# Maxima subtracted from two score tiles by one set of four 32-row products

### Which function is being tuned?

```python
x = x + xattn(layernorm(x), ctx, ctx, Wq, bq, Wk, bk, Wv, bv)     # 64 keys
# then, with x of shape (2, 1024, 256), H = 8 heads of DH = 64:
x = layernorm(x)
s = sigmoid(x @ Ws)
vals, idx = top_k(s, 3)
scores = zeros_like(s).at[bi, ti, idx].set(vals)
q = (x @ Wq).reshape(b, t, H, DH).transpose(0, 2, 1, 3)
kv = (x @ Wkv).reshape(b, t, 2, H, DH).transpose(2, 0, 3, 1, 4)
attn = softmax(einsum('bhid,bhjd->bhij', q * DH ** -0.5, k))
out = einsum('bhij,bhjd->bhid', attn, v)
proj = einsum('bhtd,hde->bhte', out, Wo) + bo[None, :, None, :]
return x_before + einsum('bhte,bth->bte', proj, scores)
```

### Which lines change?

The change does the following. One set of four 32-row products takes the maxima off both tiles of a pair: for the even tile they are added to its scores, for the odd tile they are written first and the scores are added afterwards. So `less_max` runs only at even tiles and waits until both buffers are free; the odd tile waits for nothing. The maxima lie in four rows instead of two, set by four transfers. The maxima are turned by a product with a rounded identity instead of a transpose. The order moves: `max_pair` of steps 5 and 7 comes after the score tile, the first value products at step 5 instead of 4, the denominators at step 3 instead of 1 (not in the last unit), `keep_o_lo` at the end of a unit's work on VectorE, and `weigh` at the twelfth maximum instead of the tenth.

```diff
--- before.py
+++ after.py
@@ -39,6 +39,7 @@
 
     ND = 4
     QUAD = 4
+    QR = P // QUAD
     DW = P // ND
     NS = 3
     assert B == 2 and C == CC * P and B * KEYS == P and 2 * DH == P and U * NT == P and NT == 8
@@ -59,6 +60,7 @@
 
 
         ident = sb("ident", [P, P])
+        ident_r = sb("ident_r", [P, P], F32R)
         ones_row = sb("ones_row", [1, P])
         zero = sb("zero", [P, 1])
 
@@ -73,6 +75,7 @@
         PARTS = (("qk_hi", [P, NH, HALF]), ("qk_lo", [P, NH, HALF]), ("k_hi", [P, HALF]), ("k_lo", [P, HALF]))
         stacks0, stacks1 = ([sb(f"{n}{s}", shape, F32R) for n, shape in PARTS] for s in range(2))
 
+
         minus = sb("minus", [P, P], F32R)
         max_rows = [sb(f"max_rows{s}", [P, HALF], F32R) for s in range(2)]
         v_raw = [sb(f"v_raw{s}", [P, NT, DH]) for s in range(NS)]
@@ -82,7 +85,7 @@
         bo_st = sb("bo_st", [P, 2, C], F32R)
         gate_st = sb("gate_st", [P, G // QUAD, P], F32R)
         row_max = sb("row_max", [P, NH, NT // 2, NH])
-        top_max = sb("top_max", [P, NH, NT // 2])
+        top_max = sb("top_max", [P, NH, NT // 2], F32R)
 
         den = sb("den", [WR, WL])
         rden = sb("rden", [WR, WL])
@@ -378,8 +381,9 @@
             def set_max(v):
 
                 sp.wait_ge(max_kept, v + 1)
-                for g in range(NH):
-                    sp.dma_start(max_rows[v % 2][g * DH:g * DH + 1, :].bitcast(F32).rearrange("a (t p) -> a t p", p=P),
+                for q in range(QUAD):
+                    g = q // 2
+                    sp.dma_start(max_rows[v % 2][q * QR:q * QR + 1, :].bitcast(F32).rearrange("a (t p) -> a t p", p=P),
                                  max_turn[g * NT // 2:(g + 1) * NT // 2, :].bitcast(F32)).then_inc(max_set, 16)
 
             def fetch_xT(b):
@@ -470,12 +474,13 @@
 
             nc.gpsimd.memset(ones[:, :], 1.0).then_inc(consts_done, 1)
             pool.wait_ge(consts_done, 3)
+            nc.gpsimd.tensor_copy(ident_r[:, :], ident[:, :]).then_inc(consts_done, 1)
             for s in range(2):
                 nc.gpsimd.memset(max_rows[s][:, :].bitcast(F32), 0.0).then_inc(ones_set, 1)
             nc.gpsimd.memset(minus[:, :].bitcast(F32), 0.0).then_inc(ones_set, 1)
             pool.wait_ge(ones_set, 3)
-            for g in range(NH):
-                nc.gpsimd.memset(minus[g * DH:g * DH + 1, :].bitcast(F32), -1.0).then_inc(ones_set, 1)
+            for q in range(QUAD):
+                nc.gpsimd.memset(minus[q * QR:q * QR + 1, :].bitcast(F32), -1.0).then_inc(ones_set, 1)
 
             def round_to(dst, src):
 
@@ -510,7 +515,7 @@
                 pool.dma_start(v_d[b, :, :, t * DH:(t + 2) * DH].rearrange("h p n -> p h n"),
                                v_stage[:, r % STAGES].rearrange("p h t d -> p h (t d)")).then_inc(v_stored[r % STAGES], 16)
 
-            pool.wait_ge(ones_set, 5)
+            pool.wait_ge(ones_set, 7)
             nc.gpsimd.memset(bo_raw[:, :, :], 0.0).then_inc(bo_cleared, 1)
             split_wqk(0)
 
@@ -759,7 +764,7 @@
                     exp_tile(NT * u + t)
                     if u == U - 1 and t < 4:
                         split_wo_hi(t)
-                    if t == 2 and u:
+                    if t == (3 if u + 1 < U else 2) and u:
                         keep_den(u - 1)
                     if t == 5 and u == U - 1:
                         keep_o_hi(u - 1)
@@ -1022,9 +1027,7 @@
             for u in range(U - 1):
                 for m in range(NH * NT):
                     find_max(u + 1, m)
-                    if m == 3 and u > 1:
-                        keep_o_lo(u - 2)
-                    if m == 9 and u:
+                    if m == 11 and u:
                         weigh(u - 1)
                 join_max(u + 1)
                 for half in range(NH):
@@ -1032,6 +1035,8 @@
                         keep_lo(u + 2, half)
                 if u:
                     scale_o(u - 1)
+                if u > 1:
+                    keep_o_lo(u - 2)
             for t in range(NT):
                 if t:
                     add_last(t)
@@ -1206,8 +1211,10 @@
             def turn_max(v):
 
                 pe.wait_ge(max_joined, v + 1)
-                pe.transpose(psM[0:NT, 0:P], top_max[:, :, :].rearrange("p h t -> p (h t)"),
-                             ident[:, :]).then_inc(max_turned, 1)
+                if v == 0:
+                    pe.wait_ge(consts_done, 4)
+                pe.matmul(psM[0:NT, 0:P], top_max[:, :, :].rearrange("p h t -> p (h t)"), ident_r[:, :],
+                          start=True, stop=True).then_inc(max_turned, 1)
 
 
             def logit_chunk(c):
@@ -1297,13 +1304,16 @@
 
             def score_tile(u, t):
 
+
                 n, s, (half, tile) = NT * u + t, u % NS, divmod(t, NT // 2)
                 view = slice(tile * P, (tile + 1) * P)
-                if n >= 2:
-
-                    pe.wait_ge(exp_done, n - 1)
-                else:
-                    pe.wait_ge(v_kept, G - 2 + 2 * n)
+                odd = n % 2
+                if not odd:
+                    if n >= 2:
+
+                        pe.wait_ge(exp_done, n - 1)
+                    else:
+                        pe.wait_ge(v_kept, G - 2)
                 if t == 0:
                     pe.wait_ge(lo_kept, NH * (u + 1))
                 if tile == 0:
@@ -1312,20 +1322,30 @@
                     keys = (qk_lo, k_lo) if term == 2 else (qk_hi, k_hi)
                     queries = qk_lo if term == 1 else qk_hi
                     for g in range(NH):
-                        pe.matmul(unit_half(psS[:, n % 2, :], g), keys_of(*keys, s, g, half)[:, view], queries[s][rows(g), g, :],
-                                  start=(term == 0), stop=False)
+                        mm = pe.matmul(unit_half(psS[:, odd, :], g), keys_of(*keys, s, g, half)[:, view], queries[s][rows(g), g, :],
+                                       start=(term == 0 and not odd), stop=(term == 2 and bool(odd)))
+                if odd:
+                    mm.then_inc(scores_done, 1)
 
             def less_max(u, t):
 
                 n = NT * u + t
                 if t == 0:
 
-                    pe.wait_ge(ones_set, 5)
-                    pe.wait_ge(max_set, 32 * (u + 1))
-                for g in range(NH):
-                    mm = pe.matmul(unit_half(psS[:, n % 2, :], g), minus[rows(g), :], max_rows[u % 2][rows(g), :],
-                                   start=False, stop=True)
-                mm.then_inc(scores_done, 1)
+                    pe.wait_ge(ones_set, 7)
+                    pe.wait_ge(max_set, 64 * (u + 1))
+                if n:
+
+                    pe.wait_ge(exp_done, n)
+                else:
+                    pe.wait_ge(v_kept, G)
+                for odd in range(2):
+                    for g in range(NH):
+                        q = slice((2 * g + odd) * QR, (2 * g + odd + 1) * QR)
+                        mm = pe.matmul(unit_half(psS[:, odd, :], g), minus[q, :], max_rows[u % 2][q, :],
+                                       start=bool(odd), stop=not odd)
+                    if not odd:
+                        mm.then_inc(scores_done, 1)
 
             def pv_tile(u, t):
 
@@ -1377,13 +1397,18 @@
 
             for u in range(U):
                 for t in range(NT):
-                    if u + 1 < U:
+                    if u + 1 < U and t < 5:
+                        max_pair(u + 1, t)
+                    if u + 1 < U and t == 6:
                         max_pair(u + 1, t)
                     score_tile(u, t)
-                    less_max(u, t)
-                    if u and t == 1:
+                    if t % 2 == 0:
+                        less_max(u, t)
+                    if u and t == (3 if u + 1 < U else 1):
                         denominators(u - 1)
-                    if t == 4:
+                    if u + 1 < U and t in (5, 7):
+                        max_pair(u + 1, t)
+                    if t == 5:
                         for k in range(4):
                             pv_tile(u, k)
                 if u + 2 < U:
```

### Where does the old version spend its time?

One profiled execution on the slowest core, in us unless ns is written; L12 is line 12 of the kernel. 1 busy time (PEld: TensorE's weight loads), 2 busy tenths in 40 slices (PEclk: granted clock), 3 DMA queues, 4 the chain that ended last, 5 costly groups with the idle time before them and its releaser, 6 DMA issues.

```text
span 451.0 us, 7624 instructions
## 1 busy us (share of the span) xinstructions
PE 436.6 (97%) x2888; PEld 264.7 (59%) x2888; DVE 298.5 (66%) x536; ACT 212.9 (47%) x303; POOL 296.4 (66%) x163
## 2 busy tenths in 40 slices
PE   7978999999999999999999999999999999999996
PEld 7866757755555555555555555555555555544696
DVE  5774577755695759575777775757867695766542
ACT  2435573554454535454545545545455454536300
POOL 2281501496989698969887986889698969691000
PEclk9988999999999999999999999999999999999999
DMA  8700423772122212122221222122212122150632
GB/s 278 253 18 1 116 71 106 204 252 48 49 49 74 51 51 71 52 49 52 62 70 39 57 66 49 48 49 66 48 49 47 49 49 59 38 117 2 212 118 95
DMA packets 30374, 36.49 MB, mean 81 GB/s; under 512 B 13441, under 2 KB 19970, under 8 KB 29954
## 3 DMA queue, kind: packets, MB, share of 16 engines
q1 hardware_dynamic: 27936, 31.09, 24.6%
q0 software_dynamic: 1152, 4.19, 3.1%
q10 hardware_dynamic: 1250, 0.72, 0.6%
HBM read 18.95 MB, written 8.52 MB: 61 GB/s over the span
## 4 chain that ended last, share of the span: by engine, by line
PE 84%; DMA 3%; ACT 3%; POOL 3%; DVE 3%; SPq 1%; issue 1%; POOLq 1%; DVEq 0%; ACTq 0%
PE psO L1342 24%; PE psS L1315 18%; PE psM L1203 7%; PE psS L1326 6%; PE psM L1174 6%; PE psO L1174 5%; PE psO L1203 4%; POOL acc L504 3%; DMA x_sb<-in_x_dram 3%; PE psS L1373 3%; PE psS L1229 3%; PE psM L1373 2%; PE psO L1356 2%; PE psS L1118 1%; PE psO L1118 1%; DMA max_rows<-max_turn 1%
## 5 line engine op out<-in xcount | busy, mean ns | idle before, releaser
L504 POOL TENSOR_TENSOR acc<-acc,prob 128x1024 f32<-128x1024 f32 x90 | 218.4, 2426 | 13.2 <-POOL acc L504 0.5
L722 ACT ACTIVATE prob<-psS 128x1024 f32<-128x1024 f32 x128 | 131.4, 1027 | 100.1 <-PE psS L1326 100.0
L906 DVE TENSOR_REDUCE row_max<-psM 128x1 f32<-128x512 f32 x181 | 119.7, 686 | 68.7 <-PE psO L1203 39.6
L1342 PE MATMUL psO<-prob,v_raw 128*64 128x512 f32 x512 | 116.9, 598 | 0.0
L1342 PEld LDWEIGHTS psO<-prob,v_raw 128*64 128x64 f32 x512 | 33.9, 136 | 65.7 <-issue 60.0
L504 POOL TENSOR_TENSOR acc<-prob 128x1024 f32<-128x1024 f32 x15 | 36.0, 2397 | 39.2 <-ACT prob L722 39.2
L906 DVE TENSOR_REDUCE row_max<-psO 128x1 f32<-128x512 f32 x75 | 51.6, 688 | 2.0 <-PE psM L1203 0.4
L1326 PE MATMUL psS<-max_rows,minus 64*128 64x512 f32 x256 | 51.2, 389 | 0.3 <-DMA max_rows<-max_turn 0.3
L1315 PE MATMUL psS<-qk_hi 64*128 64x512 f32 x128 | 50.5, 395 | 0.4 <-ACT prob L722 0.4
L1315 PE MATMUL psS<-qk_hi,k_hi 64*128 64x512 f32 x128 | 50.5, 395 | 0.0
L1315 PE MATMUL psS<-qk_lo,qk_hi 64*128 64x512 f32 x128 | 50.0, 391 | 0.0
(11 more groups left out here) (188 smaller groups left out, 760.0 us busy)
## 6 DMA issues: line engine op xcount, KB each, us to landing
k_hi<-qk_hi SPq DMA_DIRECT2D x32, 128.0 KB, 2.2
k_lo<-qk_lo SPq DMA_DIRECT2D x32, 128.0 KB, 2.3
v_d<-xnT POOLq DMA_DIRECT2D x8, 512.0 KB, 4.0
v_raw<-v_d SPq DMA_DIRECT2D x16, 256.0 KB, 2.9
wide<-weight_d SPq DMA_DIRECT2D x32, 128.0 KB, 2.9
x_sb<-in_x_dram SPq DMA_DIRECT2D x4, 512.0 KB, 8.5
xnT<-in_x_t_dram SPq DMA_DIRECT2D x2, 1024.0 KB, 11.8
base_d<-x_sb SPq DMA_DIRECT2D x1, 2048.0 KB, 8.7
```

Of the source, the lines that this page charges most:

```text
L504: nc.gpsimd.tensor_tensor(acc[:, u % 2, :], *ins, ALU.add).then_inc(sum_done, 1)
L722: act.activation(prob[:, s % NPB, :], psS[:, s % 2, :], ACT.Exp, scale=SCALE).then_inc(exp_done, 1)
L906: dve.reduce_max(row_max[:, g, tile, half:half + 1], max_bank(v, m), AX.X).then_inc(max_found, 1)
L1342: mm = pe.matmul(unit_half(psO, 0)[rows(half), :], v_raw[u % NS][:, t, :], unit_half(prob[:, (NT * u + t) % NPB, :], half), start=(t == 0) ...
```

### How long did it take before?

| what | value |
|---|---|
| time, median of 3 | 450.81 us (449.7 to 459.77) |
| the profiled execution | 452.78 us, span 451.0 us |
| PE busy | 436.6 us (97%) |
| VectorE (DVE) busy | 298.5 us (66%) |
| GpSimd (POOL) busy | 296.4 us (66%) |
| ScalarE (ACT) busy | 212.9 us (47%) |
| maxima steps L1326 in the chain that ended last | 6% |

### Did it help?

Run time went up by 3.1%.

The changed kernel took 464.79 us (median of 4, 463.18 to 467.5); the kernel before took 451.58 us beside it. The ratio is 1.0313, with a 95% interval of 1.0236 to 1.039: slower by 3.1%. The profiled execution took 463.18 us, its span 461.4 us against 451.0 us.

What follows compares the result with a forecast made beforehand. The prediction took TensorE as the limit. It summed -0.05 us x 15 (about -1 us), +2 us for the first unit, about +1 us for the last and -3 us for shorter DMA waits to 450 us, range 441 to 457 us.

Steps and rivals of the forecast that it cites:

- the shared step: Maxima of a tile pair: four 32-row products run side by side like two 64-row ones, saving 4 x 0.24 us per unit.
- TensorE as the only limit: Steady stretch: TensorE never idles and sets the pace, a pair of score tiles taking 2.63 us.
- The wait for both score buffers: First pair of a unit: shared step waits for the odd exponential, so no pair under about 2.85 us.
- The second pair and the two behind it: Later pairs of a unit: second, with denominators, 2.99 us against 2.63 us; the other two gain 0.24 us each.
- the turn: Turning of the maxima in each unit: a gain of perhaps 0.1 us.
- Four transfers instead of two: max_rows transfers on the DMA queue: 1.3 us more of the queue, making TensorE wait 0.5 us.
- The first unit: First unit's transfers, with TensorE already waiting: they add 2 us.
- The moved o_lo product: VectorE, behind the 2.88 us scaling: delays the next maxima where scaling is slow, about 0.1 us on average.
- The end: Last unit, without maxima to fill its waits: adds about 1 us.
- The prediction's way to slower: Four 32-row products not fully overlapping, last transfer later: 0.24 us per step, 0.3 us more wait, about 460 us; slower 0.14.

### Why was the prediction wrong?

The prediction was 450 us, no change to speak of, in a range of 441 to 457 us; the kernel took 464.79 us against 451.58 us before.

A unit below is one head of one batch, eight score tiles; its parts are medians of thirteen units, and a pair of tiles is counted from the maxima step of its first tile to that of the next pair.

**The main cause: the shared step saved no TensorE time.** The prediction took one set of four 32-row products to cost what one 64-row step costs, 0.24 us, and so to save 0.24 us per pair. The four run side by side, in 0.51 us, but at the change of tiling the weight loads no longer start ahead of their products: the last score product lasts 0.10 us longer to the next start (0.33 instead of 0.23 us), and from the set to what follows it is 0.44 us. That is 0.54 us for a pair of tiles, and 0.64 us where scores follow directly, against 0.46 us for four 64-row products in the same place. The price of a step before was also misread: three of the eight steps of a unit took 0.24 to 0.26 us, five took 0.31 to 0.37 us. All eight took 2.4 us; the four sets with what they add to the score steps around them take 2.4 us too.

Two runs show it. With the shared step kept but made of 64-row products the ratio fell from 1.0313 to 1.0132 (1.0032 to 1.0232). In thirteen units that kernel took 6.1 us less than the changed one, of the 7.4 us that the change had lost there. 4.7 us of this are in the second, third and fourth pairs of tiles, which do not wait for VectorE; in the other 1.5 us shorter waits for VectorE have a part that was not separated. With the shared sets alone, in the order of before, the kernel took 1.0249 times the time of before (1.0173 to 1.0326), part of it by waits for VectorE.

**TensorE as the only limit: wrong.** The prediction read matmuls without a gap as TensorE setting the pace. Two maxima take VectorE 1.28 us, just the distance of two pairs of maxima before (0.34 + 0.70 + 0.24 us). A maxima step taken away ahead of such a pair becomes a wait. With the odd maxima steps left out of the kernel before it took 445.25 us beside 453.93 us, a ratio of 0.9834: 7.5 us won where 64 x 0.24 us is 15 us. So in the order of before the gain of 0.24 us at each pair was not there to be had even with free sets. In the new order the third and fourth pairs do not wait for VectorE: with each maximum found over half of its scores they took the same time. What cheaper sets would have won there was not run.

**The wait for both score buffers: the size came out, by luck.** The prediction gave the first pair of a unit 2.85 us, bound by two exponentials. In a unit of the changed kernel without other waits it is 0.44 + 0.34 + 0.94 + 0.34 + 0.79 = 2.85 us. But it is VectorE's pace that holds the pair there (the 0.94 us). The exponentials stand only 0.09 us behind: with VectorE's maxima halved the pair still took 2.76 us, now waiting for the odd exponential, 0.06 us from its end to the step where the prediction had 0.15 us. The thirteen units together became only 1.9 us shorter.

**The second pair and the two behind it: mis-sized.** The prediction had 2.99 us for the second pair with the denominators in it; it took 3.26 us (264.85 to 268.11 us). It had 0.24 us less each for the third and fourth; the third took 2.70 instead of 2.66 us, the fourth, counted to the projections, 1.56 instead of 1.60 us. All three carry what the changes of tiling cost. So a unit without other waits changed by -0.05 us at the turn, +0.25 us up to its first maxima step, and -0.44, +0.63, +0.04 and -0.04 us in its pairs: 0.4 us more (0.57 us as a mean of all thirteen), where the prediction had 0.05 us less. With no gain from the sets, the waits that the change brought are left over as the loss: 0.15 us for the transfers, 0.15 us for VectorE in the first pair (the 0.94 us against 0.79 us) and, as a mean, 0.19 us for the five units that took 0.5 us more are 0.49 of the 0.57 us.

**Four transfers instead of two: direction right, size too large.** The queue issued four in 2.56 us against 1.32 us for two. The wait ahead of a unit's first maxima was put at 0.5 us and is about 0.15 us (a score step of 0.93 to 0.97 us in most units against 0.79 us). With four transfers and 64-row products the same score step took 0.93 to 1.01 us in all but one unit, against 0.70 us elsewhere in the unit, and with two transfers in the new order 0.70 us; so it is the transfers and not the tiling that TensorE waits for. The first unit was to lose 2 us and lost 1.5 us, 0.9 us of it ahead of its first maxima step (2.00 instead of 1.14 us).

**The moved o_lo product: put at 0.1 us a unit.** Five of the thirteen units take about 0.5 us more than the others, four of them by a wait of 0.5 us at the second pair of maxima. In these five the product took 1.31 us and not the 0.68 us of the prediction. Putting it back did not help (1.0238, 1.0159 to 1.0317): the wait moved to the third pair of maxima, 0.23 us in twelve of the thirteen units. The new order alone made the kernel before 1.0116 times slower (1.0031 to 1.0201).

**The end: partly missed.** The last pair of maxima was moved behind the last score tile; where no projections follow it, TensorE waits for the joined maxima (1.98 us from the pair to the turn, against 1.04 us from the last maxima step before), so that unit takes 1.3 us more. Another 1.9 us was lost behind it, where 1 us was foreseen. Of this, 1.4 us are at the first maxima step of the last unit, 5.95 us after the last turn instead of 4.59 us. What goes with that wait is not the number of transfers but how far ahead of them the output weights are fetched. Where the fetch was issued 4.3 to 4.7 us ahead (the kernel before, the same without its odd maxima steps, the sets alone with their four transfers), the step came 4.6 us after the turn; where it was 3.0 us ahead, in the changed kernel, 5.95 us; with 2.4 us, in the new order alone with two transfers, 6.49 us. That the fetch delays the transfers was not tested by itself.

The prediction's way to slower, that the four products would not overlap fully and the last transfer land later, named the right step and the wrong reason: the products overlap, the weight loads at the changes of tiling do not, and the transfers were quicker than feared. Its 460 us do not follow from its own figures either: 64 steps dearer by 0.24 us and 15 waits longer by 0.3 us are 20 us more, about 470 us.

### What carries over to other kernels?

Price a finer tiling of TensorE by the distances of starts where the tiling changes, not by the products: a short set between others pays for entering and leaving. Before counting a step removed from an engine that looks full, compare its cadence with the other engine that paces it; two equal cadences look like one busy engine. Where several limits lie within a tenth of a microsecond, removing one uncovers the next, so an edit gains in full only if it shortens all of them.

### What did the runs show of the hardware that I had not expected?

- Entering 32-row products from 64-row ones costs 0.10 us, and the same again where 64-row scores follow (score step 0.80 instead of 0.70 us). Entering the denominators' products of 32 columns costs the same: the score step ahead of them is 0.79 us. Weight loads then start with their matmuls, while inside one tiling they start 0.23 us ahead. The Trainium skill, "TensorE: Matmul & The Clock Gate", section "Step-by-step: what each phase is for", says that loads are pulled ahead of matmuls in flight when the row groups don't conflict or when they go to the background weight buffer; within one tiling the trace agrees, with its 0.23 us.
- VectorE's product of two SBUF operands took either 0.68 us or 2.5 to 2.9 us for the same shape, beside a sum on GpSimd. In the kernel before, a few hundredths of a microsecond decide. Where both started at 275.97 us, the product took 0.68 us and the sum 2.90 us instead of 2.4 us; where the sum had started at 254.43 us and the product at 254.46 us, the sum took 2.37 us and the product 2.88 us. So the median of the scaling was 0.70 us before and 2.57 us after. With 64-row products in the shared step the scaling took 0.68 us and the o_lo product behind it, at 254.41 us, took 2.86 us: the loss went to the next product of this kind.
- The turned maxima as a product with rounded operands took 0.22 us instead of 0.27 us, 0.05 us a unit.
